# TensorE's order in the loop's pass: part of the c products ahead of the output projection, c_lo at the pass's head on VectorE

## The diff under test

On VectorE, `c_rest` (it makes c_lo) follows c and its high part at the head of every pass, ahead of kv and the scan; it used to stand behind the scan, except in the last pass. On TensorE, the c products of gates 0 and 1 move ahead of the output projection, and those of gate 2 stand right behind the y transposes, ahead of the z transposes. In pass 7 the r*o transposes used to stand between the products of gates 0 and 1; now they stand behind all c products, as in the other passes.

```diff
--- before.py
+++ after.py
@@ -624,8 +624,7 @@
                 if before2:
                     c_new(t - 2)
                     c_high(t - 2)
-                    if not now:
-                        c_rest(t - 2)
+                    c_rest(t - 2)
 
                 if t == 0:
                     front1(2, 0)
@@ -642,8 +641,6 @@
                                            ALU.mult, ALU.add).then_inc(s("scan"), 1)
                 if nxt2 and before2:
                     front1(t + 2, par)
-                if now and before2:
-                    c_rest(t - 2)
                 if nxt2 and before:
                     stats1(t + 2, par)
                 if now:
@@ -835,6 +832,11 @@
                 wait(pe, "ro", t + 1)
                 transpose4(ps_o, ro.rearrange("p (n d) -> p n d", n=NT)).then_inc(s("t3"), 1)
 
+            def gates_c(t, which):
+                for g in () if t == 0 else which:
+                    wait(pe, "gate2", GATES * (t - 1) + g + 1)
+                    product3(ps_gate[g][:], wc_hi[:, g], wc_lo[:, g], c_hi[:], c_lo[:], True, False)
+
             def slot1(t, par):
                 tp, qpar = t - 1, 1 - par
                 now = t < T
@@ -855,6 +857,10 @@
                         out1_c(6)
                     elif nxt2 and t > 1:
                         th(t + 2)
+                if now:
+                    if before:
+                        wait(pe, "c2_lo", tp)
+                        gates_c(tp, (0, 1))
                     wait(pe, "scan", t + 1)
                     wait(pe, "x2", t)
                     t_e.matmul(ps_o[:], w_t[:, 11], s_sb[:], start=True, stop=True).then_inc(s("o_mm"), 1)
@@ -872,18 +878,16 @@
                     transpose4(ps_t, y_rows[:, qpar]).then_inc(s("t2"), 1)
                     if not now:
                         out2_x(3)
+                if now and before:
+                    gates_c(tp, (2,))
+                elif before:
+                    wait(pe, "c2_lo", tp)
+                    gates_c(tp, range(GATES))
                 if nxt and before:
                     t1(t + 1, qpar)
-                if before:
-                    wait(pe, "c2_lo", tp)
-                    for g in range(0 if tp == 0 else GATES):
-                        if t == T - 1 and g == 1:
-                            attention_rows(t)
-                        wait(pe, "gate2", GATES * (tp - 1) + g + 1)
-                        product3(ps_gate[g][:], wc_hi[:, g], wc_lo[:, g], c_hi[:], c_lo[:], True, False)
                 if t == 0:
                     out1_x(7)
-                if now and t < T - 1:
+                if now:
                     attention_rows(t)
                 if t == 0:
                     out1_c(7)
```

## The program it belongs to

```python
def ffn(x):                       # layers 1 and 3, x: [T=8, 512, 128]
    for xt in x:                  # c: [512, 128], starts as in_c
        ft = sigmoid(xt @ wf.T + c @ uf.T + bf)
        it = sigmoid(xt @ wi.T + c @ ui.T + bi)
        gt = tanh(xt @ wc.T + c @ uc.T + bc)
        c = ft * c + it * gt
    return tanh(x @ wo.T + c @ uo.T + bo)

def attn(x):                      # layer 2: each of the 8 steps is a batch of 512 positions
    xn = layernorm(x, ln_w, ln_b)
    prev = xn shifted by one position, zero first
    k, v = (xn * tmk + prev * (1 - tmk)) @ Wk.T, the same with tmv, Wv
    r = sigmoid((xn * tmr + prev * (1 - tmr)) @ Wr.T)
    S_t = sigmoid(decay_w) * S_(t-1) + k_t * v_t       # along the positions
    return x + r * (S @ Wo.T)

x = x + 0.5 * ffn(layernorm(x))
x = x + attn(layernorm(x))
x = x + 0.5 * ffn(layernorm(x))
```

## Baseline

| | |
|---|---|
| time of three runs | 184.88, 184.91, 186.42 us; median 184.91 |
| span of the profiled execution, first to last instruction | 183.1 us |
| granted TensorE clock, mean over the span | 0.996 |
| busy share: TensorE, VectorE, ScalarE, GpSimd | 89%, 76%, 61%, 63% |
| start of GpSimd's ig (L422) in five passes following each other | 96.57, 109.20, 121.83, 134.47, 147.04 us |
| GpSimd's work from one ig to the next: from 109.20 to | 120.54 us, then 1.30 idle |
| chain of waits, shares of the span | GpSimd 38%, TensorE 26%, issue 15%, VectorE 12%, ScalarE 5% |

### One profiled run, no edit

How to read it: one execution, slowest core, us unless ns; L and a number is a source line. 1 busy time by engine, 2 the same in 40 slices (tenths; PEclk the granted TensorE clock), 3 DMA queues, 4 the chain that set the end, 5 groups by cost and what they waited for, 6 DMA issues and landing times.

```text
span 183.1 us, 2916 instructions
## 1 busy us (share of the span) xinstructions
PE 163.9 (89%) x869; PEld 126.6 (69%) x869; DVE 138.3 (76%) x381; ACT 111.9 (61%) x229; POOL 114.7 (63%) x203
## 2 busy tenths in 40 slices
PE   6899999999789899979899799898996996989992
PEld 3378888897666586758588486584783874867781
DVE  3997999889966566679978959879776786664464
ACT  3589888986224745779566765874594635524460
POOL 1867999933811889889978969869869081430000
PEclk9999999999999999999999999999999999999998
DMA  6910000000000000000000000000000000000056
GB/s 192 377 62 2 4 2 2 4 0 0 0 2 4 0 0 0 0 0 5 0 0 0 2 0 2 4 0 0 0 0 0 4 2 0 2 0 0 4 225 234
DMA packets 2896, 5.18 MB, mean 28 GB/s; under 512 B 448, under 2 KB 448, under 8 KB 2880
## 3 DMA queue, kind: packets, MB, share of 16 engines
q1 hardware_dynamic: 2592, 4.72, 7.2%
q10 hardware_dynamic: 288, 0.27, 0.4%
HBM read 2.89 MB, written 2.10 MB: 27 GB/s over the span
## 4 chain that ended last, share of the span: by engine, by line
POOL 38%; PE 26%; issue 15%; DVE 12%; ACT 5%; DMA 2%; DVEq 0%; POOLq 0%; ACTq 0%
POOL sc L319 11%; PE bank L701 7%; PE bank L695 6%; PE bank L697 5%; PE bank L696 5%; POOL ig L422 4%; POOL sc L321 4%; POOL res L387 4%; POOL sc L317 4%; ACT y_rows L164 4%; POOL ig L371 3%; POOL sc L316 3%; DVE fc L525 3%; POOL sc L325 2%; DVE c L551 2%
## 5 line engine op out<-in xcount | busy, mean ns | idle before, releaser
L164 ACT ACTIVATE y_rows<-X,sc 128x128 f32<-128x128 f32 x56 | 23.8, 487 | 17.8 <-POOL sc L321 17.7
L695 PE MATMUL bank<-x_hi,wx_hi 128*128 128x256 f32 (+1 forms) x88 | 31.2, 355 | 0.6 <-DVE x_lo L656 0.4
L696 PE MATMUL bank<-x_hi,wx_lo 128*128 128x256 f32 (+1 forms) x88 | 29.1, 331 | 0.0
L697 PE MATMUL bank<-x_lo,wx_hi 128*128 128x256 f32 (+1 forms) x88 | 29.1, 330 | 0.0
L319 POOL TENSOR_TENSOR sc<-sc,minus_half 128x4 f32<-128x4 f32 (+1 forms) x25 | 27.2, 1088 | 2.1
L695 PE MATMUL bank<-c_hi,wc_hi 128*128 128x256 f32 (+1 forms) x71 | 24.8, 349 | 3.4 <-DVE c_lo L559 3.4
L282 ACT ACTIVATE gate<-bank,v_cols 128x512 f32<-128x512 f32 x21 | 14.5, 690 | 14.8 <-PE bank L697 14.6
L697 PE MATMUL bank<-c_lo,wc_hi 128*128 128x256 f32 (+1 forms) x71 | 23.1, 325 | 0.0
L696 PE MATMUL bank<-c_hi,wc_lo 128*128 128x256 f32 (+1 forms) x71 | 23.1, 325 | 0.0
L207 ACT ACTIVATE gate<-bank,v_cols 128x256 f32<-128x256 f32 x42 | 16.8, 471 | 6.9 <-PE bank L697 6.9
L525 DVE TENSOR_TENSOR fc<-gate,c 128x256 f32<-128x256 f32 (+1 forms) x21 | 16.5, 787 | 4.4 <-ACT gate L282 3.7
(11 more groups left out here) (97 smaller groups left out, 377.7 us busy)
## 6 DMA issues: line engine op xcount, KB each, us to landing
X<-x SPq DMA_DIRECT2D x8, 256.0 KB, 4.8
out<-X SPq DMA_DIRECT2D x8, 256.0 KB, 2.0
w_t<-weights SPq DMA_DIRECT2D x2, 256.0 KB, 4.6
w_t<-weights ACTq DMA_DIRECT2D x1, 256.0 KB, 3.9
v_cols<-vectors ACTq DMA_DIRECT2D x1, 5.5 KB, 3.1
```

The lines of the kernel that those rows point to most:

```text
L164: i = sc_e.activation(dst[:, n], src[:, n], ACT.Identity, scale=sc[:, ln, par, scale_at, n:n + 1], bias=sc[:, ln, par, bias_at, n:n + 1])
L695: t_e.matmul(dst, w_hi, r_hi, start=start, stop=False)
L696: t_e.matmul(dst, w_lo, r_hi, start=False, stop=False)
L697: return t_e.matmul(dst, w_hi, r_lo, start=False, stop=stop)
```

## Measured

Faster: a run takes 2.9% less time than it did.

The changed kernel took 180.21 us (median of 4 runs, 179.62 to 180.51) against 185.0 us for the kernel before (median of 4, 184.88 to 186.42): a ratio of 0.9714, 95% interval 0.9673 to 0.9754, faster. In a second set the same kernel took 178.97 us against 186.16, ratio 0.9645 (0.9593 to 0.9696). The forecast was 182.4 us within 181.0 to 184.2: the direction was right, the gain about twice as large as forecast (4.8 us, where 2.6 were forecast) and outside the range. The time of the kernel before varies too: over all sets it took either 184.8 to 185.2 us or 185.7 to 186.4, so a part of the difference between the two ratios is its own.

A forecast was written before the change was run, and what follows sets the result against it. VectorE's ring was to bound middle passes at 12.2 us instead of 12.63: five passes win 2.3 us, the seventh about 0.2, so 184.9 - 2.5 = 182.4 us, 8 times in 10 between 181.0 and 184.2.

The forecast's parts named there:

- VectorE's ring: Middle passes, one fc to the next: 7.95 us to a plus 4.25 us, 12.2 us in all, against the old pass of 12.63.
- both halves act together: Middle passes: six c products (1.4 us) leave TensorE's stretch, gates 1.1 to 1.3 us earlier; VectorE's ring gives half back.
- from fc to the projection 5.04 us: Middle pass, start of fc to output projection: 4.35 us before, 5.04 with c_lo (0.68 us) ahead of kv and the scan.
- the two remaining ones: Projection to a: about 1.0, 0.6, 0.7 and 0.6 us; a to next fc: 4.25 us, from 4.62 less a 0.37 wait.
- GpSimd's work: Middle pass: GpSimd has 11.3 us of work within the forecast 12.2 us from one fc to the next.
- the five gains: Five passes of the loop win about 0.45 us each, 2.3 us together.

## Afterwards

### Why the prediction was right in direction and too small in size

**The main cause.** A pass of the middle loop fell from 12.63 to 11.37 us, and five such passes give 6.4 us. It is made of two things. Six of the nine c products (1.4 us) left TensorE's stretch between the y rows and the gates, for the time in which TensorE waited for the scan. That took GpSimd's chain off the limit: its y rows held up the y transposes by 0.55 us before and by nothing after. What limits the pass now is VectorE's ring, the operations that lead from one fc to the next (fc, c, c_lo, kv, scan, projection, transposes, a, a_lo, X, statistics, fc), with TensorE's own list almost level with it. And that ring was shorter than its pieces before had been, since fc (gate times c, on VectorE) no longer ran into ig (the product of the two other gates, on GpSimd): it took 0.66 us instead of 1.25. By an estimate, the second is 0.6 of the 1.26 us, as the pass moved one for one with fc where only fc's length was changed.

**Right: both halves act together.** The prediction counted c_lo (0.68 us), moved ahead of the scan, as a price that the moved c products earn back. With c_lo moved alone, the stretch from the projection of pass 1 to that of pass 7 took 73.45 us against 73.36 before and 67.92 with the full change; with TensorE's order alone the projection waited 1.75 us for c_lo and the kernel took 189.88 us, where the kernel before took 185.75 in the same set.

**Right, but with a second limit close behind: VectorE's ring sets the pass.** The prediction had the ring's length as the new pass. Distances round a ring always add up to the pass, here 4.54 + 2.75 + 4.08 us, so the sum alone shows nothing. What shows it is that the pass follows the ring: with two small operations ahead of ig fc was 0.27 us longer and the pass 0.27 us longer too; with the z transposes ahead of gate 2's c products they came 0.66 us earlier, fc was 1.07 us longer, and the pass was 0.45 us longer. But TensorE's own list is almost as long, which the prediction did not look at. The profile has TensorE busy for 11.37 of the 11.37 us of a middle pass, its chain of waits stays on TensorE alone from 83 to 128 us, and from the projection of pass 2, which the c products had held back, to that of pass 3 it took 11.26. So a still shorter ring would gain only about 0.1 us a pass, an estimate from 11.37 less 11.26 that no run tested.

**Wrong: the length of that ring, forecast at 12.2 us and measured at 11.37.** The term of the sum that failed is "from fc to the projection 5.04 us", which was the old distance of 4.35 plus c_lo's 0.69. It measured 4.54. The old distance held an fc of 1.25 us; fc alone takes 0.66. Wherever fc met ig it ended 0.54 to 0.56 us after ig's end: at an overlap of 0.70 us it took 1.25 us, at 0.58 us 1.12, and with fc starting 0.11 us behind ig 1.73. The Trainium skill ("SBUF — State Buffer", Summary: rules for kernel authors) says that where a VectorE instruction has two SBUF inputs and a GpSimd instruction reads SBUF, the second of the two to issue is blocked until the first finishes. The trace agrees: fc, the second, ended 0.54 to 0.56 us after ig in four kernels (the one before, the one with c_lo moved alone, the one with two operations ahead of ig, the one with the z transposes first). The prediction took a duration from a row without asking what ran beside it, and the change moved the two apart: ig now starts 1.22 us ahead of fc instead of 0.59. So 0.5 us of the miss of 0.83 us a pass were in this term. The other 0.3 us were in the two remaining ones: 2.75 instead of 2.9 from the projection to a, 4.08 instead of 4.25 from there to fc.

**Missed, in favour: the same collisions on GpSimd's side.** A 128x4 operation of its scalars took 0.91 us when it started inside the scan and 0.20 when ahead of it; from ig to the y rows the chain shrank from 4.92 to 4.24 us. The prediction's claim that GpSimd's work (11.3 us in the kernel before) stays below the pass held, but barely: two small operations added behind ig lengthened that chain by 1.55 us and the kernel took 183.67 us.

**Missed, against: one transition.** Between the projections of passes 1 and 2 the time grew by 0.97 us. With c_lo moved alone it grew by 0.70, since c_lo (0.69 us) comes ahead of the scan before any shorter pass has paid for it. The rest goes with TensorE's part: in the changed kernel the projection started 0.31 us after the scan's end, right behind the six c products. The prediction counted the five gains and not this. The passes' 6.4 us less 1.0, with 0.5 us behind the projection of pass 7, are 6.0 us; the forecast had 2.5.

**Noise in the measured time.** In the first profile after, layer one took 1.5 us longer than in the kernel before. TensorE was granted half its full clock (1.2 instead of 2.4 GHz) for all of the stretch from 9.2 to 13.8 us and for parts of the stretches on both sides (mean clock 0.90 and 0.86). In the stretch from 4.6 to 9.2 us, in which the clock fell, TensorE had been busy for 2.50 us. The same kernel in another execution kept the full clock with TensorE busy for 2.66 us there, and its span was 176.9 instead of 178.7 us. That loss is part of the 180.21 us, so the change itself lies further from the forecast than the measured time shows. Why the clock fell in one execution and not in the other is not shown, nor is it shown that the other executions of the first set (179.62 to 180.23 us) lost their time in the same way, as they have no profile.

### What to carry to other kernels

Before a row's duration goes into a sum, look at what the engine that shares its memory path was doing: a VectorE instruction with two SBUF inputs beside a GpSimd one has one length alone and another in a collision, and a change of order moves it from one to the other. Here fc alone was worth about 0.6 us a pass, and a further step in the right direction (z transposes 0.7 us earlier) lost 0.45 us a pass by meeting ig again. When work is moved to fill a wait, move its input too, and sum the ring of the engine that pays for it. Sum the list of the engine whose wait is filled as well: here TensorE's list left only about 0.1 us a pass below the new one.

### What the runs showed of the hardware that was not expected

- fc (two 128x512 inputs in SBUF) took 0.66 us alone and up to 1.73 us beside GpSimd's ig, while ig stayed at 1.29 to 1.30 us in every kernel. In these collisions ig had started first, and it was not slowed.
- VectorE's statistics beside the same ig (one SBUF input each) took 0.88 us for four, where they took 0.87 without it in the kernel before.
- The blocking goes the other way as well: GpSimd's 128x4 product took 0.20 us alone and 0.91 us when it began inside VectorE's scan, ending with it.
- One and the same kernel had two lengths of layer one, 1.8 us apart at the start of the loop (projection at 69.91 and 71.69 us), with the granted clock at 0.50 in one and at 1.00 in the other in a stretch of 4.6 us.
